# Products without a reader in TensorE's waits, from the last batch of cross attention to the router

## The diff under test

A helper writes `n` products of 512 columns into a PSUM bank that nobody reads before it is written anew. It is called in the last batch from the fifth step on (12 products ahead of the transposes in steps five and six, which also wait first for the last projection's split; 5 behind the transposes in steps five to eight), ahead of the last `spread` (4), around both halves of the logits (5 and 3, 5 and 2), and ahead of the ranks (11).

```diff
+            def unread(n, bank, a, b):
+                for _ in range(n):
+                    pe.matmul(ps[:, bank, :], a, b, start=True, stop=True)
...
                 if last_batch and s >= STEPS - 2:
                     output_projection(s - (STEPS - 2))
+                elif last_batch and s >= CHUNKS:
+                    pe.wait_ge(proj_split, LAST_UNITS)
+                    unread(12, 6, qbd_hi[:, s, :], k_mix[:, s, 0:BANK])
                 for c in range(CHUNKS):
...
                     last.then_inc(pt_ready, 1)
+                if last_batch and s >= CHUNKS:
+                    unread(5, 6, qbd_hi[:, s, :], k_mix[:, s, 0:BANK])
...
             context(B - 1, STEPS - 1)
+            unread(4, 6, wo_hi[:, 0, 0:P], wo_hi[:, 0, :])
             spread(B - 1)
...
             for half in range(2):
                 turn_half(half)
+                unread(5, 3, wo_hi[:, 0, 0:P], wo_hi[:, 0, :])
                 logits_half(half)
+                unread(3 - half, 3, wo_hi[:, 0, 0:P], wo_hi[:, 0, :])
             pe.wait_ge(logits_t_ready, 2)
...
             last.then_inc(logits_turned, 1)
+            unread(11, 3, wo_hi[:, 0, 0:P], wo_hi[:, 0, :])
             pe.wait_ge(numbers_ready, 6)
             pe.wait_ge(keep_ready, 1)
```

## What the kernel has to compute

```python
x = x + xattn(layernorm(x), ctx, ctx, ...)   # x (8, 64, 512), ctx (8, 1601, 384), 16 heads of 32
x = x + attn(layernorm(x), ...)              # HD == ROPE: its values have width 0, it adds 0
x = x + ffn(layernorm(x), ...)

def ffn(x, router_w, router_b, w1, b1, w2, b2):      # E = 8, hidden 2048, top_k = 2
    logits = x @ router_w + router_b
    keep = one_hot(top_k(logits, 2)).sum(-2) > 0
    gating = softmax(where(keep, logits, -1e30))
    h = relu(x @ w1[e] + b1[e]); y = h @ w2[e] + b2[e]
    return sum over e of y * gating[:, e]
```

## Where the time went without the edit

| | |
|---|---|
| time, median of 3 runs | 1180.57 us (1180.32 to 1184.05) |
| the profiled execution, its own time | 1183.44 us |
| its span | 1181.7 us |
| TensorE busy | 1127.9 us (95%) |
| VectorE busy | 984.8 us (83%) |
| ScalarE busy | 725.7 us (61%) |
| GpSimd busy | 495.2 us (42%) |
| mean granted TensorE clock | 0.979 |
| share of the chain that ended last: PE, DVE, ACT | 89%, 4%, 4% |
| TensorE's waits from 745 to 840 us: for `pt_mix` (scores) | 3.7 us, 2 times |
| ... for `keep` (ranks) | 3.3 us, once |
| ... for `probs` (transposes) | 3.0 us, twice |
| ... for `xt_lo` (logits) | 2.9 us, twice |
| ... ahead of the last `context` ("issue") | 1.8 us, once |
| ... for `rinv_t` (`spread`) | 1.2 us, once |

### One profiled run, no edit

How to read it: one execution, slowest core, us unless ns; L and a number is a source line. 1 busy time by engine, 2 the same in 40 slices (tenths; PEclk the granted TensorE clock), 3 DMA queues, 4 the chain that set the end, 5 groups by cost and what they waited for, 6 DMA issues and landing times.

```text
span 1181.7 us, 24893 instructions
## 1 busy us (share of the span) xinstructions
PE 1127.9 (95%) x8016; PEld 1077.0 (91%) x8016; DVE 984.8 (83%) x2290; ACT 725.7 (61%) x1499; POOL 495.2 (42%) x429
## 2 busy tenths in 40 slices
PE   4899999999999999999999999877999999999996
PEld 3799999999999999999999999865899999999996
DVE  6568888888888989889888888877888888888886
ACT  3455656656566565655656565633577777777774
POOL 5366555556647556565655654320011111111111
PEclk9899999999999999999999999996899999999999
DMA  5231212212122121211212120312777877778874
GB/s 184 80 94 42 64 54 60 63 52 60 43 72 60 43 72 40 63 50 62 63 49 63 43 60 24 118 46 99 244 243 236 269 238 236 234 246 270 237 234 116
DMA packets 81644, 136.74 MB, mean 116 GB/s; under 512 B 11529, under 2 KB 36233, under 8 KB 81617
## 3 DMA queue, kind: packets, MB, share of 16 engines
q1 hardware_dynamic: 78496, 129.12, 34.3%
q0 software_dynamic: 3120, 7.28, 2.9%
HBM read 130.29 MB, written 6.09 MB: 115 GB/s over the span
## 4 chain that ended last, share of the span: by engine, by line
PE 89%; DVE 4%; ACT 4%; issue 1%; DMA 1%; DVEq 1%; POOL 0%; ACTq 0%; SPq 0%; POOLq 0%
PE ps L1530 16%; PE ps L414 13%; PE ps L416 12%; PE ps L415 12%; PE ps L1385 8%; PE ps L1439 7%; PE ps L1531 6%; PE ps L1423 5%; PE ps L1424 4%; PE ps L1523 1%; ACT y_gated L875 1%; PE ps L1397 1%; PE ps L1566 1%; DMA wq_raw<-in_wq_dram 1%; ACT w_hi L799 1%
## 5 line engine op out<-in xcount | busy, mean ns | idle before, releaser
L555 POOL TENSOR_TENSOR ctx_hi<-ctx_raw,no_query 128x1152 fp32r<-128x1152 f32 x64 | 142.4, 2225 | 292.3 <-PE ps L416 282.8
L963 DVE SCALAR_TENSOR_TENSOR k_mix<-ps,bk_sb,k_mix 64x384 fp32r<-64x384 f32 (+1 forms) x256 | 162.3, 634 | 82.2 <-ACT k_mix L716 78.0
L756 ACT ACTIVATE probs<-ps,negmax 128x1152 f32<-128x1152 f32 x64 | 78.3, 1223 | 198.4 <-DVE negmax L1045 198.4
L414 PE MATMUL ps<-wv_hi,ctx_hi 128*128 128x256 f32 (+1 forms) x624 | 181.8, 291 | 6.6 <-DVE k_mix L963 6.4
L559 POOL TENSOR_TENSOR ctx_lo<-ctx_raw,ctx_hi 128x1152 fp32r<-128x1152 f32 x64 | 179.6, 2807 | 5.0
L416 PE MATMUL ps<-wv_hi,ctx_lo 128*128 128x256 f32 (+1 forms) x624 | 175.7, 282 | 0.0
L415 PE MATMUL ps<-wv_lo,ctx_hi 128*128 128x256 f32 (+1 forms) x624 | 174.9, 280 | 0.0
L1530 PE MATMUL ps<-xg_mix,w_hi 128*128 128x320 f32 x584 | 165.7, 351 | 0.6 <-DVE h_sum L1223 0.6
L716 ACT ACTIVATE k_mix<-ps,bk_sb 64x384 fp32r<-64x384 f32 (+1 forms) x256 | 150.8, 589 | 25.2 <-PE ps L416 20.8
L1530 PE MATMUL ps<-h_mix,w_hi 128*128 128x320 f32 x576 | 161.4, 349 | 2.8 <-DVE h_mix L1229 1.9
L1058 DVE TENSOR_TENSOR pt_mix<-ps,pt_mix 128x384 fp32r<-128x384 f32 (+1 forms) x256 | 142.3, 580 | 2.8 <-ACT pt_mix L767 2.8
(11 more groups left out here) (203 smaller groups left out, 2707.1 us busy)
## 6 DMA issues: line engine op xcount, KB each, us to landing
w_raw<-in_w_dram SPq DMA_DIRECT2D x76, 1024.0 KB, 5.6
ctx_raw<-in_ctx_t_dram SPq DMA_DIRECT2D x48, 576.0 KB, 3.8
ctx_raw<-in_ctx_t_dram SPq DMA_DIRECT2D x16, 673.5 KB, 4.1
q_both<-q_scratch SPq DMA_DIRECT2D x14, 128.0 KB, 3.2
x<-in_x_dram SPq DMA_DIRECT2D x1, 1024.0 KB, 5.5
wq_raw<-in_wq_dram SPq DMA_DIRECT2D x1, 1024.0 KB, 7.8
q_scratch<-q_out SPq DMA_DIRECT2D x1, 1024.0 KB, 5.6
wo_raw<-in_wo_dram SPq DMA_DIRECT2D x1, 1024.0 KB, 5.4
```

The source lines that it names most:

```text
L414: pe.matmul(acc_ap, a_hi, b_hi, start=start, stop=False)
L555: nc.gpsimd.tensor_tensor(ctx_hi[slot][:, :, 0:n], ctx_raw[slot][:, :, 0:n], no_query[:].rearrange("p (o i) -> p o i", o=1).broadcast_to([ ...
L963: last = nc.vector.scalar_tensor_tensor(out=k_mix[other, 2 * a + i, cols], in0=ps[rows, bank, 0:m], scalar=bk_sb[rows, a:a + 1], in1=k_mix ...
```

## Measured

Change in run time: -0.19%.

The changed kernel takes 1179.72 us (median of 20 runs, 1178.89 to 1181.68); the kernel before, run in turn with it, 1182.68 us (median of 20, 1180.04 to 1184.84). The ratio is 0.9981, 95% interval 0.9973 to 0.9988: faster by about 2.2 us (0.0019 x 1182.68), between 1.4 and 3.2. It is the ratio of the means; the medians lie 2.96 us apart, as the times of both kernels lie in groups (the changed one has 14 runs from 1178.89 to 1180.02 and six from 1181.19 to 1181.68). The profiled execution took 1179.54 us, its span 1177.8; TensorE is busy 1135.2 us (96%) instead of 1127.9, and its mean granted clock is 0.987 instead of 0.979.

A forecast was written before the change was run, and what follows sets the result against it. It took TensorE's half-speed clock after waits for VectorE, between 757 and 838 us, as the cost to remove: -1.0 - 1.6 - 1.0 - 1.3 + 0.3 = -4.6 us, so 1176.0 us, range 1171.0 to 1179.5.

The forecast's parts named there:

- Falls of the clock after waits cost time, and filled waits prevent them: 757 to 838 us: after TensorE's waits its clock falls to 1.2 GHz; with added products work behind should run at 2.4.
- Twelve products ahead of the transposes in each of steps five and six come out even: Steps five and six: 2.8 us of products in a 1.74 us wait, transposes shrinking from 2.96 to about 1.6; nearly even.
- Scores and context of step seven gain 1.0: Scores and context at 773 to 777 us: gain about 1.0 us.
- five products behind its transposes cost 0.3: Step seven: five added products behind the transposes delay scores by about 0.3 us.
- Eight products of the output projection give 8 x 0.20 = 1.6 us: Output projection at 797 to 800 us: eight products gain 0.20 us each, 1.6 us in all.
- The second logits gain 1.0: Second half of the logits at 810 to 813 us: gains about 1.0 us.
- Ranks and counts gain 1.3: Ranks and counts behind the wait for keep: gain about 1.3 us.
- Nothing beyond that up to 838 us: Rest up to 838 us: no gain counted, as the clock probably falls again through the 7.12 us of gate products with b2.
- The other reason given: Rest up to 838 us: the gather of rows takes its time either way, as TensorE's speed does not shorten it.

## Review

### Why the direction was right and the size wrong

The prediction was 1176.0 us, 4.6 us less than the 1180.57 that it started from; the changed kernel took 1179.72, 2.2 us (1.4 to 3.2) less than the kernel before in runs taken in turn. The main cause of the outcome is the granted clock: 74 products that nobody reads, put into TensorE's waits, keep it at 2.4 GHz through the end of attention, the output projection and the logits, and VectorE, next on the chain, lets only part of what TensorE saves arrive. That part is 2.93 us between the two profiled executions, from the first scores of the last batch's fifth step to the first turn of gathered rows ("the stretch": 75.58 us before, 72.65 after). With the products cut from 128 rows to 8, same number, place and columns, the clock fell in the midst of those of steps five and six and the kernel took 1189.88 us, ratio 1.0054; without the products, their two added waits kept, the ratio was 1.0011.

- *Falls of the clock after waits cost time, and filled waits prevent them.* Right up to 816 us: the granted clock is 1.00 from 754 to 816 us, where the kernel before had four falls; over 20 runs the mean clock was 0.987 each time, in 31 runs of the kernel before 0.977 to 0.984. It does not hold everywhere: with six more products of 128 rows in the wait for VectorE's selection TensorE was busy without a break from 816 us on and the clock still fell, to a mean of 0.71 from 818 to 820 us.
- *Twelve products ahead of the transposes in each of steps five and six come out even, as the transposes behind them get shorter.* Right for step five, where they shrink from 2.96 to 1.58 us and end 0.47 us earlier; by way of ScalarE, GpSimd and VectorE 0.31 of it reaches the third group of scores in step seven. In step six it came out even by luck: the transposes there were hardly shorter than before (1.58 against 1.64 us) and started 1.40 us later, and the five products behind the transposes of steps five and six, which the sum leaves out, were not free either. None of it counted, because the scores of step seven wait for VectorE anyway (2.77 us in the kernel before). In an execution in which the clock stayed up in step five without any product there, these scores came 1.27 us earlier than before, 0.96 earlier than with the products.
- *Scores and context of step seven gain 1.0; five products behind its transposes cost 0.3.* Right: 1.09 and, up to the last `context` and its `spread`, 0.2.
- *Eight products of the output projection give 8 x 0.20 = 1.6 us.* This step failed. TensorE does gain 1.52 us, but the layernorm on VectorE behind it takes 1.04 back: its chain of additions and statistics now ends later than the products it adds. In the kernel before, VectorE waited only 0.52 us for the last of these products, and 0.48 us is what arrived. Four more products without a reader (0.95 us) inside the output projection moved nothing: the first logits started at 49.87 us of the stretch with and without them.
- *The second logits gain 1.0.* Nearly right: 0.84 by the turn of the logits.
- *Ranks and counts gain 1.3.* This step failed too. TensorE needs 2.4 us instead of 4.2 from ranks to the end of the gates' transposes, but then waits 1.56 us for VectorE's selection, whose own chain from `keep` on shortened by 0.26 us only. In the kernel before, that selection had ended 0.06 us before TensorE began its search for rows. Six products put into the new wait left the stretch at 72.68 us, against 72.65.
- *Nothing beyond that up to 838 us, as the clock falls again with the products of the gates and b2.* Right: these products take 7.12 us in both traces, at 0.50, also with the wait ahead of them filled. The other reason given, that the gather takes its time either way, is not what the trace shows: the turn of gathered rows follows the end of the b2 products at once in both kernels.

The two failed terms are 1.6 + 1.3 = 2.9 us of the sum, of which 0.48 and 0.44 arrived (the second with 0.18 on the way to `keep`); the other terms came out 0.3 us better than the sum has them. The rest of the miss is the base: the sum was taken from 1180.57 us, the median of three runs, while the profile that it was read from was an execution of 1183.44 us, and 20 runs of the same kernel have their median at 1182.68. Of the 3.7 us between 1176.0 and 1179.72, 2.1 are this base.

### What to carry to other kernels

A product without a reader in a wait of TensorE is worth the work at half clock that it prevents, but only as far as TensorE ends last behind it: add up the other engine's chain between the same two points before booking the gain, as the fill turned TensorE's lead into 1.0 and 1.6 us of new waiting. How long that engine waits for TensorE at the end of the work can be read from the trace before the change: here 0.52 us of waiting gave 0.48. What held the clock here were products of 128 rows, though not in every wait; the same number with 8 rows cost 6 us instead of saving 2. And take base and terms from executions of the same kind: where falls of the clock vary from run to run, a median of three and one profile can stand 2 us apart.

### What the hardware showed beyond that

The place where the clock falls is not fixed by the program. The kernel before had 0.50 from 760 to 762 us and from 798 to 800; a kernel with the same code up to there had 1.00 in both. The very start varies in the same way: the first products of the query projection took 0.43 us each in the profiled execution of the kernel before and 0.23 in the changed one, though neither differs there. (The granted clock is given as 1.00 there in both, so the two levels are read from the lengths alone.) The Trainium skill (TensorE: Matmul & The Clock Gate, section What's actually happening) calls the point where the clock rises "run-variable"; these traces agree: the first six products take 2.90 us in one and 1.63 in the other. Their chains of waits (start us, us, engine and line), the kernel before first:

```profile
19.35 0.77 PE ps L414
20.12 0.43 PE ps L415
...
```

```profile
19.11 0.47 PE ps L414
19.58 0.23 PE ps L415
...
```

All eight profiles begin the fifth step between 753.06 and 755.43 us. And a TensorE that is busy 2.00 of 2.00 us can stay at 0.50: the b2 products, of 8 rows, do so for 7.12 us in every trace of this case, and in the changed kernel the products of 128 rows behind them do so up to 832 us.
